# Q, K and V projections with six column blocks and pipelined sets, in one program block with the attention behind them

### Which function is being tuned?

```python
xq = (x @ Wq).reshape(b, s, N_HEADS, HEAD_DIM)
xk = (x @ Wk).reshape(b, s, N_KV_HEADS, HEAD_DIM)
xv = (x @ Wv).reshape(b, s, N_KV_HEADS, HEAD_DIM)
xq = apply_rotary_emb(xq)
xk = apply_rotary_emb(xk)
...
scores = jnp.einsum('bqhd,bkhd->bhqk', xq, xk) / math.sqrt(HEAD_DIM)
...
probs = jax.nn.softmax(scores.astype(jnp.float32), axis=-1).astype(xq.dtype)
out = jnp.einsum('bhqk,bkhd->bqhd', probs, xv).reshape(b, s, N_HEADS * HEAD_DIM)
```

### What does the change do?

Four things are done together. K is no longer doubled: the K set's lower 64 rows hold K and its upper 64 rows hold V, so that there are six column blocks; V is turned within each chunk. The sets are pipelined: the low part of one set is made after the rotation of the next, `rot` has two buffers, each pair of cosine and sine products is one instruction of 1,024 columns with a broadcast table, and loops over chunks are unrolled. Weights are loaded through ScalarE's queue and `x` through SyncE's, the first chunk in two halves. Projections, exact maxima and attention are the parts of one block: attention's constant rows are filled by GpSimd and its first queries and keys are loaded in the projections' third chunk, and the end waits on single semaphores.

```diff
-COLS = 7
+COLS = 6
...
-def project_qkv(nc, x_t, w_qkv, cos, sin, ident_dram, q_s, k_s, m_s, values, ident, bound, loose):
...
+def project_qkv(nc, c, ins, q_s, k_s, m_s, values, ident, bound, loose, place, q_st, k_st, load_queries, load_norms, k_blank, q_ones,
+                bounded):
...
+        acc = [until_built.enter_context(nc.psum_tensor(f"acc{s}", [P, 2, CHUNK], F32)) for s in range(N_SETS)]
+        small = until_built.enter_context(nc.psum_tensor("small", [P, CHUNK], F32))
+        v_ps = until_built.enter_context(nc.psum_tensor("v_ps", [P, CHUNK], F32))
...
+        x_rows = x_t.rearrange("(c p) n -> p c n", p=P)
+        for z in range(2):
+            sp.dma_start(xs[0][:, z * K_HALF:(z + 1) * K_HALF, :], x_rows[:, z * K_HALF:(z + 1) * K_HALF, chunk_cols(0)]
+                         ).then_inc(x_first[z], DMA)
+        sp.dma_start(cos_s[:], ins["cos"]).then_inc(table_in, DMA)
+        sp.dma_start(sin_s[:], ins["sin"]).then_inc(table_in, DMA)
+        sp.dma_start(xs[1][:], x_rows[:, :, chunk_cols(1)]).then_inc(x_in[1], DMA)
+        sp.dma_start(ident[:], ins["ident"]).then_inc(ident_in, DMA)
+        for n in (2, 3):
+            sp.wait_ge(x_split, n)
...
+        def load_first(parity):
+            for s in range(1, N_SETS):
+                sp.wait_ge(stored[s], 2 * SET_STORES * DMA)
+            for z in range(2):
+                sp.wait_ge(k_blank, 2 * parity + z + 1)
+                sp.wait_ge(q_ones, 2 * parity + z + 1)
+                load_queries(sp, z, parity, 0, parity)
+        for n in range(CHUNKS):
+            store_set(n, 0)
+            if n >= 1:
+                if n == 3:
+                    sp.wait_ge(norm_stored, 2 * NORM_STORES * DMA)
+                    for parity in range(2):
+                        for z in range(2):
+                            load_norms(sp, z, parity, 0, parity)
+                store_norms(n - 1)
+            if n == 2:
+                load_first(0)
+            store_set(n, 1)
+            if n == 2:
+                load_first(1)
+            store_set(n, 2)
+        store_norms(CHUNKS - 1)
...
+    def scalar(act):
+        for s in range(N_SETS):
+            act.dma_start(w[:, :, w_cols(s)], w_qkv.rearrange("(c p) n -> p c n", p=P)[:, :, w_cols(s)]).then_inc(w_in[s], DMA)
...
+        for n in range(CHUNKS):
+            for s in range(N_SETS):
+                i, rows = n * N_SETS + s, rows_of(s)
+                act.wait_ge(projected, 2 * i + 2)
+                if i >= 1:
+                    act.wait_ge(summed, i)
+                nc.scalar.activation(sq[rows], acc[s][rows], ACT.Square).then_inc(squared, 1)
+                if s == 0:
+                    if n >= 1:
+                        act.wait_ge(v_turned, n)
+                    nc.scalar.activation(v_t[P // 2:P], acc[0][P // 2:P], ACT.Copy).then_inc(v_copied, 1)
+                elif s == 2:
+                    act.wait_ge(v_turned, n + 1)
+                    nc.scalar.activation(values[:, n * TILES:(n + 1) * TILES, :], v_ps[:].rearrange("p (t d) -> p t d", d=P), ACT.Copy
+                                         ).then_inc(v_kept, 1)
+                if n == CHUNKS - 1 and s == N_SETS - 1:
+                    norms(n)
+                act.wait_ge(turned, i + 1)
+                if n >= 1:
+                    act.wait_ge(stored[s], n * SET_STORES * DMA)
+                nc.scalar.activation(parts[rows, s, :, 0, :], rot[i % 2][rows], ACT.Copy).then_inc(high, 1)
+                if s == 0 and n + 2 < CHUNKS:
+                    split_x(n + 2)
...
+        def multiply(i):
+            n, s = divmod(i, N_SETS)
+            rows, at = rows_of(s), n * CHUNK % SEQ
+            for j, table in enumerate((cos_s, sin_s)):
+                if j == 0:
+                    dve.wait_ge(squared, i + 1)
+                    if i >= 1:
+                        dve.wait_ge(turned, i)
+                by = table[rows, at:at + CHUNK].unsqueeze(1).to_broadcast([rows.stop, 2, CHUNK])
+                last = tt(prod[rows, 2 * j:2 * j + 2, :], acc[s][rows], by, ALU.mult)
+            last.then_inc(products, 1)
+        def turn(i):
+            rows, r = rows_of(i % N_SETS), rot[i % 2]
+            dve.wait_ge(products, i + 1)
+            if i >= 2:
+                dve.wait_ge(low, i - 1)
+            tt(r[rows, 0, :], prod[rows, 0, :], prod[rows, 3, :], ALU.subtract)
+            tt(r[rows, 1, :], prod[rows, 2, :], prod[rows, 1, :], ALU.add).then_inc(turned, 1)
+        def make_low(i):
+            s = i % N_SETS
+            rows = rows_of(s)
+            dve.wait_ge(high, i + 1)
+            tt(parts[rows, s, :, 1, :], rot[i % 2][rows], parts[rows, s, :, 0, :], ALU.subtract).then_inc(low, 1)
...
+        LAST = CHUNKS * N_SETS - 1
+        for i in range(LAST):
+            n, s = divmod(i, N_SETS)
+            multiply(i)
+            turn(i)
+            if i >= 1:
+                make_low(i - 1)
+            if s == 1 and n >= 1:
+                find_least(n - 1)
+                split_norms(n - 1)
+        multiply(LAST)
+        dve.wait_ge(normed, CHUNKS)
+        nc.vector.tensor_reduce(least[0:96, CHUNKS - 1:CHUNKS], norm[0:96, :], AX.X, ALU.min).then_inc(top_least, 1)
+        dve.wait_ge(top_least, 1)
+        nc.vector.tensor_reduce(least_row[0:96, :], least[0:96, :], AX.X, ALU.min).then_inc(top_least, 1)
...
+        dve.wait_ge(top_done, 4)
+        for z in range(2):
+            set_bound(0, z)
+        turn(LAST)
+        make_low(LAST - 1)
+        for z in range(2):
+            set_bound(1, z)
+        split_norms(CHUNKS - 1)
+        make_low(LAST)
...
+        for p in range(2):
+            for z in range(2):
+                rows = slice(64 * z + 32, 64 * z + 64)
+                nc.gpsimd.memset(k_st[p][rows, :].bitcast(F32), 0.0).then_inc(k_blank, 1)
+                pool.wait_ge(k_blank, 2 * p + z + 1)
+                nc.gpsimd.memset(q_st[p][rows, :, :].bitcast(F32), 1.0).then_inc(q_ones, 1)
+                pool.wait_ge(q_ones, 2 * p + z + 1)
...
+        for n in range(CHUNKS):
+            if n >= 1:
+                pe.wait_ge(x_split, n + 2)
+            for j in range(COLS):
+                s, half = divmod(j, 2)
+                if half == 0:
+                    if n == 0:
+                        pe.wait_ge(w_split, s + 1)
+                    else:
+                        pe.wait_ge(products, (n - 1) * N_SETS + s + 1)
+                        if s == 0:
+                            pe.wait_ge(v_copied, n)
+                terms = [(k, a, b) for k in range(KC) for a, b in ((w_hi, x_hi), (w_hi, x_lo), (w_lo, x_hi))]
+                for i, (k, a, b) in enumerate(terms):
+                    if n == 0 and j == 0 and i % (3 * K_HALF) == 0:
+                        pe.wait_ge(x_split, k // K_HALF + 1)
+                    last = nc.tensor.matmul(acc[s][:, half, :], a[:, k, j * P:(j + 1) * P], b[:, k, chunk_cols(n)],
+                                            start=i == 0, stop=i == len(terms) - 1)
+                last.then_inc(projected, 1)
+                if j == 0 and n >= 1:
+                    norms(n - 1, 2)
+                elif j == 2:
+                    norms(n, 0)
+                elif j == 3:
+                    turn_values(n)
+                elif j == 4:
+                    norms(n, 1)
+        norms(CHUNKS - 1, 2)
+        pe.wait_ge(top_least, 2)
+        nc.tensor.transpose(small[0:1, 0:P], least_row[:], ident[:]).then_inc(top_turned, 1)
+        pe.wait_ge(top_least, 4)
...
+    def where_loose(eng, body):
+        eng.wait_ge(*projections["top"])
+        with eng.If(eng.value_load(loose[0:1, 0:1], min_val=0, max_val=1) > 0):
...
-        load_rows(sp, 0, 0, 0, 0, first=True)
-        load_rows(sp, 0, 1, 0, 1, first=True)
...
-        load_rows(act, 1, 0, 0, 0, first=True)
-        load_rows(act, 1, 1, 0, 1, first=True)
...
+                    if g < 2:
+                        pe.wait_ge(bounded, 2 * (g + 1))
...
-        project_qkv(nc, ins["x_t"], ins["w_qkv"], ins["cos"], ins["sin"], ins["ident"], q_s, k_s, m_s, values, ident, bound, loose)
-        exact_maxima(nc, q_s, k_s, m_s, ident, bound, loose)
...
+        projections, projected = project_qkv(nc, c, ins, q_s, k_s, m_s, values, ident, bound, loose, place, **first)
+        maxima = exact_maxima(nc, c, q_s, k_s, m_s, ident, bound, loose, place, first["k_st"], first_loaded, first["load_norms"],
+                              (first["bounded"], 4), projected)
+        def sync(sp):
+            projections["sync"](sp)
+            maxima["sync"](sp)
...
-    cols = [w_k[:, :, 0], w_k[:, :, 0], w_k[:, :, 1], w_k[:, :, 1]]
+    w_v = f("L0_attn_Wv")
+    cols = [w_k[:, :, 0], w_v[:, 0:P // 2], w_k[:, :, 1], w_v[:, P // 2:P]]
     for s in range(SETS):
         cols += [w_q[:, s, :, 0], w_q[:, s, :, 1]]
-    cols.append(f("L0_attn_Wv"))
```

(163 more changed lines are left out.)

492 lines of the change are left out of this document (175 added, 317 removed).

### Where does the old version spend its time?

One profiled execution on the slowest core, in us unless ns is written; L12 is line 12 of the kernel. 1 busy time (PEld: TensorE's weight loads), 2 busy tenths in 40 slices (PEclk: granted clock), 3 DMA queues, 4 the chain that ended last, 5 costly groups with the idle time before them and its releaser, 6 DMA issues.

```text
span 779.5 us, 12626 instructions
## 1 busy us (share of the span) xinstructions
PE 713.8 (92%) x4380; PEld 451.0 (58%) x4380; DVE 424.1 (54%) x802; ACT 434.3 (56%) x605; POOL 164.4 (21%) x168
## 2 busy tenths in 40 slices
PE   2889980899999999999997999999999999999993
PEld 1667750333333333333336888887777777777882
DVE  3377785345654656456464663474333333453996
ACT  4333440899999999999983744311222222331245
POOL 0600003400000000000001812224322222205881
PEclk9999995799999999999998999999999999999997
DMA  8144337556665667676439311604975555523574
GB/s 313 54 142 137 108 120 157 139 106 104 125 98 93 108 118 122 88 115 106 96 82 285 135 55 55 203 1 157 375 256 167 164 166 163 154 96 102 170 234 162
DMA packets 58794, 109.69 MB, mean 141 GB/s; under 512 B 11568, under 2 KB 23984, under 8 KB 58736
## 3 DMA queue, kind: packets, MB, share of 16 engines
q1 hardware_dynamic: 42500, 71.53, 37.3%
q0 software_dynamic: 6320, 20.71, 9.2%
q10 hardware_dynamic: 9916, 16.68, 6.5%
HBM read 72.45 MB, written 31.98 MB: 134 GB/s over the span
## 4 chain that ended last, share of the span: by engine, by line
PE 57%; issue 10%; ACT 6%; POOL 6%; DMA 3%; DVE 2%; SPq 1%; ACTq 0%; DVEq 0%; POOLq 0%
PE out_ps L755 13%; PE ring L738 11%; PE bank L1569 9%; PE bank L1440 6%; ACT prob L619 5%; PE bank L1400 5%; PE bank L1579 4%; POOL y_g L984 4%; PE bank L1550 2%; PE bank L1485 2%; POOL late_act_lo L972 1%; PE bank L1411 1%; PE bank L1423 1%; DMA x_g<-x_scratch,table 1%; DMA d_x<-o_t 1%
## 5 line engine op out<-in xcount | busy, mean ns | idle before, releaser
L619 ACT ACTIVATE prob<-ring 128x1024 f32<-128x1024 f32 (+1 forms) x320 | 266.2, 1029 | 22.4 <-PE ring L738 22.4
L755 PE MATMUL out_ps<-prob,v_st 128*32 128x512 f32 (+3 forms) x1536 | 157.8, 498 | 0.3 <-DVE prob L718 0.3
L738 PEld LDWEIGHTS ring<-q_st,k_st 64*128 64x128 f32 x768 | 66.9, 187 | 149.1 <-ACT prob L619 89.5
L738 PE MATMUL ring<-q_st,k_st 64*128 64x512 f32 (+3 forms) x768 | 131.7, 412 | 21.2 <-DMA q_st<-m_scratch 19.4
L718 DVE TENSOR_TENSOR prob<-prob,cap 128x256 f32<-128x256 f32 (+1 forms) x192 | 96.2, 516 | 79.1 <-ACT prob L619 77.3
L1569 PE MATMUL bank<-w_all,x_t 128*128 x376 | 91.6, 386 | 0.0
L1569 PEld LDWEIGHTS bank<-w_all,x_t 128*128 128x128 f32 x376 | 67.7, 190 | 8.9
L1131 ACT ACTIVATE gate<-bank 128x128 f32<-128x128 f32 x47 | 13.0, 278 | 101.2 <-PE bank L1569 101.2
L978 POOL DMA_INDIRECT x_g<-x_scratch,table x47 | 44.6, 950 | 96.1 <-PE bank L1550 94.4
L327 PE MATMUL acc<-x_hi,w_hi 128*128 x112 | 47.0, 419 | 15.2 <-DVE w_lo L214 15.0
L755 PEld LDWEIGHTS out_ps<-prob,v_st 128*32 128x32 f32 x1536 | 33.5, 108 | 39.4 <-issue 28.2
(11 more groups left out here) (220 smaller groups left out, 1133.3 us busy)
## 6 DMA issues: line engine op xcount, KB each, us to landing
y_scratch<-y ACTq DMA_DIRECT2D x47, 256.0 KB, 2.5
q_scratch<-parts SPq DMA_DIRECT2D x32, 256.0 KB
w_all<-in_w_gate_up SPq DMA_DIRECT2D x16, 512.0 KB, 8.8
q_st<-q_scratch SPq DMA_DIRECT2D x30, 256.0 KB
k_st<-k_scratch SPq DMA_DIRECT2D x90, 64.0 KB
x<-in_x_t SPq DMA_DIRECT2D x4, 1024.0 KB, 7.0
rows<-in_x SPq DMA_DIRECT2D x4, 1024.0 KB, 11.6
o_c<-o_t SPq DMA_DIRECT2D x64, 64.0 KB, 3.9
```

Source lines behind the costliest of these rows:

```text
L619: nc.scalar.activation(prob_view(kt, j, a, b), score_view(ring[n % 3], kt, half, j), ACT.Exp, scale=SCALE).then_inc(expd, 1)
L738: last = nc.tensor.matmul(view[:, 2 * z + jj if j is None else z, :], k_st[parity][rows, kt * P:(kt + 1) * P], q_st[parity][rows, jj, a:b] ...
L755: last = nc.tensor.matmul(out_ps[VW * h:VW * (h + 1), a:b], v_st[g % 2][:, kt, :], prob_of(kt)[:, h, a - first_of(kt):b - first_of(kt)], s ...
```

### How fast was the old version?

| what | value |
|---|---|
| time, median of 3 | 780.23 us (779.36 to 780.45) |
| time of the profiled execution | 781.23 us |
| its span, first to last instruction | 779.5 us |
| mean granted TensorE clock | 0.967 |
| busy share: TensorE, VectorE, ScalarE, GpSimd | 92%, 54%, 56%, 21% |

### Faster or slower?

Run time went down by 3.6%.

The changed kernel takes 752.54 us (median of 4, 751.38 to 753.53) beside 779.81 us of the kernel before in the same runs: a ratio of 0.964, with a 95% interval of 0.9629 to 0.9652. It is faster by 27.3 us, inside the range of the prediction (741 to 757), 5.5 us above its 747 us. The profiled execution took 753.53 us, its span is 751.8 us.

A forecast was written before the change was run, and what follows sets the result against it. Attention was taken to run at ScalarE's pace, so its start near 105 us instead of 138.69, 33.5 us earlier, less about half a microsecond given back, comes off the end: 780.2 - 33 = 747 us, range 741 to 757.

The forecast's parts named there:

- What bounds: Whole kernel: serial until attention, then ScalarE is busy 20 of 20 us, so an earlier first exponential comes off the end.
- The opening: Before the first projection matmul: one set of weights and half a chunk on two queues, start at 9 us, before 14.96.
- The projections: Four projection chunks: one column block less saves 11 us, the set loop becomes the bound, last products start near 94 us.
- The loop between two sets: Projections: a set's square, products, rotation and high part, taken as 6.24 us from the kernel before.
- The eleven loops with their copies: Projections after the first set: loops 68.6 us, norm copies 3.8 and copies of x about 4.
- The junction: From the last set's products to the first exponential: about 11 us instead of 29, attention starting near 105 us.
- What is given back: Start of attention: VectorE's leftover low parts and a cold TensorE cost about half a microsecond.
- The way to slower: Projections: TensorE, waiting in every set, stays at half clock; time about 806 us; chance of slower 0.03.

### Why was the prediction nearly right?

The main cause of the 27.3 us is that attention's first queries, keys and norms no longer wait for the end of the projections. In the kernel before, 29.3 us passed from the last set's products to the first exponential; after, 10.9. With those loads alone put back behind the projections, and everything else of the change kept, the kernel took 769.75 us, 17.2 more, and the passage was 30.6 us. So the loads explain most of the gain, and what the barriers' absence and the early constants give without them was not visible in that run. The missing column block is second: with its 48 matmuls put back the kernel took 760.29 us, 7.7 more. With each low part made right after its own rotation again it took 754.22 us, 1.7 more, in intervals that overlap; the other parts of the pipelining were not undone. The first matmul started 4.2 us earlier, and no run put that back alone. These figures were each measured with the rest of the change in place and need not add up to 27.3.

Step by step:

- What bounds: attention runs at ScalarE's pace, so an earlier first exponential comes off the end. Right for its steady state (20.00 of 20 us busy after, as before), but the start of attention is not steady: 31.5 us gained at the first exponential were 28.8 at the last.
- The opening, forecast to start at 9 us: 10.78. The first weights used to reach ScalarE at 4.86 us; on two queues, with both halves of the first chunk of `x` in flight beside them, they reached it at 7.19. The gain was 4.2 us where 6 were forecast. That the two queues are the cause was not tested by a run of its own.
- The projections, forecast with ScalarE's and VectorE's loop as the bound of every chunk and the last products near 94 us: 96.27. The loop alone was the bound in the first two chunks (22.6 and 21.6 us, with TensorE idle for 2 us each). In the third, TensorE was busy for 18.62 of 18.64 us and the loop ran on too, with no wait for TensorE over 0.1 us, so that neither alone was the bound; only ahead of the last set did ScalarE wait for TensorE, 0.96 us. The loop between two sets had been taken as 6.24 us, its period in a kernel where TensorE filled the time; left alone it takes 5.94 (products at 70.84 and 76.78 us). Three rotations beside GpSimd's split of `x` took 1.1 to 1.2 us more each, which no term had. From the first matmul to the first products the forecast had 8 us; it took 10.1, as the first twelve matmuls came 0.43 us apart and the first square then stood behind ScalarE's copy of the second chunk of `x`. The eleven loops with their copies took 75.4 us where 77 were forecast. These errors nearly cancelled, by luck, and most of the 2.3 us by which the last products came late is the opening's 1.8.
- The junction, forecast at 11 us: 10.94. The size is right in part by luck: the path had one wait more than forecast, 8.2 us of ScalarE for a store of norms. With that store moved ahead, the passage was 9.2 us, the first exponential came 1.7 us earlier and the time was 752.05 us, no different: VectorE's leftovers held the first mask at 109.5 us in both. With the leftovers moved behind the first masks too, the first mask came 3.1 us earlier, but the later stores and the loads behind them stalled TensorE by 3.0 us at 143 us, and the time was 752.49 us.
- What is given back, forecast at half a microsecond for VectorE's leftover low parts and for TensorE at its lower clock when attention starts: 3.8 us. This is the term that was mis-sized. It makes 3.3 us of the 5.5 by which the forecast was too low; the other 2.2 are the first exponential, at 107.21 us where 105 was forecast. The two causes that the forecast named are not what cost it in the main: the granted clock was 0.50 there before and after, and the idle time behind the first six exponentials 1.26 us before and 1.29 after. 2.7 us of the 3.8 lie in attention. Most of that is a collision that the early start set up: GpSimd's split of the output weights, which began 24.3 us earlier while the exponentials began 31.5 us earlier, now falls on VectorE's masks, which took 892 instead of 449 ns. With the split moved to mask-free stretches, those masks took 429 ns, first to last exponential were 266.9 us as before the change, and the kernel took 750.35 us. The remaining 1.1 us lie behind attention: from the last exponential to the end of the span it is 374.1 us before and 375.2 after. In the traces of the six variants of the changed kernel, none of which touches that part, the same stretch took 373.4 to 376.2 us, so these 1.1 us are not told apart from the scatter between executions.
- The way to slower, TensorE kept at half clock through the projections: it did not happen; the granted clock was 1.00 in every chunk from 20.87 us on.

On the collision the Trainium skill has a rule, in "SBUF — State Buffer", section "SBUF: two separate sides": VectorE and GpSimd share a pair of ports as an exclusive lock, "not a bandwidth split", and a VectorE operation with two SBUF inputs takes it against a GpSimd operation that reads SBUF. The trace agrees in three places: masks, with both inputs in SBUF, doubled beside the split; a rotation with both inputs in SBUF ended at 25.17 us, 0.5 us after the 4.6 us split of `x` beside it, and the two others of its kind ended 0.6 us after theirs; and products, with one input in PSUM, took 1.21 us beside that split and the same without it.

### What carries over to other kernels?

When two stages are joined, follow the first operands of the second back to their stores: moving their loads ahead of the first stage's end was worth 17 us here, and with the loads left behind, on one queue, the passage was as long as it had been with barriers. After a large shift, look for a side engine's work that has moved by another amount (24.3 us here, where attention moved 31.5): it now runs beside something else. And check an earlier start at the next in-order engine: a first exponential 1.7 us earlier was worth nothing while the first mask stood still.

### What did the runs show of the hardware that was not expected?

- In this kernel it went with the operands' place whether VectorE was slowed beside GpSimd: within one 4.6 us GpSimd operation the products with a PSUM input took 1.21 us, their usual time, and the rotation with two SBUF inputs 1.92 us instead of 0.69. Beside a fill by GpSimd, which reads nothing, a low part with two SBUF inputs kept its usual 1.22 us (61.74 us). GpSimd lost too, but less: its subtractions of 128x512 took up to 1.60 us beside the masks and 1.28 alone.
- With weights on one queue and `x` on another, the first weights did not reach ScalarE sooner than on one queue with the weights first: its first copy of them began 2.3 us later, at 7.19 us against 4.86, though issued 0.1 us earlier.
